# Turning a layer's eight late node tiles on VectorE instead of TensorE, with the features of every weight matrix taken in steps of four

### Which function is being tuned?

```python
def _sage_conv(x, src, dst, Wp, bp, Wl, bl, Wr):
    h = jax.nn.relu(x @ Wp.T + bp)
    agg = jax.ops.segment_sum(h[src], dst, num_segments=N)
    cnt = jax.ops.segment_sum(jnp.ones((src.shape[0],), x.dtype), dst, num_segments=N)
    agg = agg / jnp.maximum(cnt, 1.0)[:, None]
    return agg @ Wl.T + bl + x @ Wr.T

h = jnp.maximum(_layernorm(x), 0.0)
z = _relu_ln(_sage_conv(h, src, dst, Wp0, bp0, Wl0, bl0, Wr0), g0, be0)
z = _relu_ln(_sage_conv(z, src, dst, Wp1, bp1, Wl1, bl1, Wr1), g1, be1)
return x + _sage_conv(z, src, dst, Wp2, bp2, Wl2, bl2, Wr2)
```

### What was edited?

The late tiles are no longer loaded into `rows_in` and turned on TensorE. Two loads, of four tiles each, bring them from DRAM into `quads` with the 32-row blocks exchanged, as soon as VectorE has turned the last edge tiles out of that half; VectorE turns them, one ahead of the split, into the two buffers that the edge turns used. The split of the first three moves from the last four edge steps to the three steps ahead of them. VectorE's turn delivers features in steps of four, so Wr takes them in that order too, and with it the turns of the 213 node tiles that stay on TensorE, which now read every fourth element of a row. The second copies of gain and shift go.

```diff
 def blocks_turned_until(l, t):
-    return l * (EDGE_TILES - PE_TURNS) + t - PE_TURNS
+    return l * (EDGE_TILES - PE_TURNS + LATE) + t - PE_TURNS
...
 def late_turns(l, s):
-    first = LATE_TURNS * (s - (EDGE_TILES - GROUP))
-    return range(first, first + LATE_TURNS) if first >= 0 and late_count[l] else []
+    first = EDGE_TILES - GROUP
+    return [j for j in range(late_count[l]) if s == (first - XT_RING + j if j < XT_RING else first + (j - XT_RING) // 2)]
...
 def load_r(l):
     for k in range(K):
-        sp.dma_start(stage[:, k, :], weights[l]["Wr"][k * P:(k + 1) * P, :]
+        sp.dma_start(stage[:, k, :], weights[l]["Wr"].rearrange("(p k) n -> k p n", k=K)[k]
                      ).then_inc(r_loaded[k], DMA)
...
+def load_late_quads(l, h):
+    first = (product_count[l] + h * GROUP) * P
+    rows = node_x[first:first + GROUP * P, :].rearrange("(i q j) c -> j (i q) c", i=GROUP, q=QUADS)
+    sp.wait_ge(e_block_turned, blocks_turned_until(l, EDGE_TILES - (1 - h) * GROUP))
+    for a in range(QUADS):
+        sp.dma_start(quads[a * BLOCK:(a + 1) * BLOCK, h, :, :, :].rearrange("p i q c -> p (i q) c"),
+                     rows[:, :, a * P:(a + 1) * P]).then_inc(late_quads_loaded[h], DMA)
...
     if l:
         all_added(sp, EDGE_TILES * l)
-        sp.wait_ge(turned, late_turn_no(l - 1, LATE - 1) + 1)
+        for g in (GROUPS - 2, GROUPS - 1):
+            sp.wait_ge(e_quads_loaded[g % 2], quads_loaded(l - 1, g))
         for u in range(IN_RING):
             load_node(l, u)
...
     all_xn_stored(sp, l)
-    for j in range(LATE):
-        t = product_count[l] + j
-        last = (EDGE_TILES - IN_RING + j) // GROUP
-        sp.wait_ge(e_quads_loaded[last % 2], quads_loaded(l, last))
-        sp.dma_start(rows_in[:, j, :], node_x[t * P:(t + 1) * P, :]).then_inc(late_loaded[j], DMA)
+    for h in range(LATE // GROUP):
+        load_late_quads(l, h)
...
 # TensorE
-def by_feature_block(rows):
-    return rows.rearrange("p (k c) -> p k c", k=K)
-
 def by_feature_step(rows):
     return rows.rearrange("p (c k) -> p k c", k=K)

 def node_turn(l, t):
     u = unit_of[l][t]
     pe.wait_ge(n_xn, l * NODE_TILES + u + 1)
-    turn(by_feature_block(xn[:, u % XN_RING, :]), node_turn_no(l, t))
+    turn(by_feature_step(xn[:, u % XN_RING, :]), node_turn_no(l, t))
...
-def late_turn(l, j):
-    pe.wait_ge(late_loaded[j], DMA * (l + 1))
-    turn(by_feature_block(rows_in[:, j, :]), late_turn_no(l, j))
...
 for s in range(EDGE_TILES):
     g, i = s // GROUP, s % GROUP
-    for j in late_turns(l, s):
-        late_turn(l, j)
     if g + 1 < GROUPS:
         project(l, g + 1, i)
     edge_product(l, s)
...
 # ScalarE
 def late_xt_high(l, j):
-    c = late_turn_no(l, j)
-    act.wait_ge(turned, c + 1)
+    act.wait_ge(e_block_turned, late_blocks_turned_until(l, j + 1))
     if j == 0:
+        act.wait_ge(e_projected, EDGE_TILES * (l + 1) - GROUP)
+    if j == XT_RING:
         act.wait_ge(e_projected, EDGE_TILES * (l + 1))
     if j == 2 * XT_RING:
         act.wait_ge(e_product, EDGE_TILES * (l + 1) - GROUP)
-    S.activation(late_xt(True, j), bank[c % 2][:], ACT.Identity if l else ACT.Relu
+    S.activation(late_xt(True, j), edge_turned[:, j % 2].rearrange("p k c -> p (k c)"),
+                 ACT.Identity if l else ACT.Relu
                  ).then_inc(xt_high_done, 1)
...
 # VectorE
+def late_block_turn(l, j):
+    h, i = j // GROUP, j % GROUP
+    if i == 0:
+        dve.wait_ge(late_quads_loaded[h], QUADS * DMA * (l + 1))
+    if j >= 2:
+        dve.wait_ge(xt_low_done, late_no_of(l, j - 1))
+    V.transpose(edge_turned[:, j % 2].rearrange("p k (q j) -> p q k j", q=QUADS),
+                quads[:, h, i].rearrange("p q (i k) -> p q k i", k=K)).then_inc(e_block_turned, 1)
...
+        if s == EDGE_TILES - PE_TURNS:
+            late_block_turn(l, 0)
         for j in late_turns(l, s):
+            if j + 1 < LATE:
+                late_block_turn(l, j + 1)
             late_xt_low(l, j)
```

More of the change, by code:

```diff
@@ L40 @@
 LATE_OUT_AT = (-8, -6, -4, -2, 0)
-LATE_TURNS = 2
 WARM = 20
@@ L91, in sage_kernel @@
     assert GROUP_ROWS % 2 == 0 and XT_RING * K * P <= K * GROUP_ROWS
-    assert out.shape[0] == TABLE_ROWS and LATE == IN_RING and LATE_TURNS * GROUP == LATE
+    assert out.shape[0] == TABLE_ROWS and LATE == 2 * GROUP
     with ExitStack() as ctx:
@@ L127, in sage_kernel @@
         shift = sb("shift", [P, K], F32)
-        gain_p = sb("gain_p", [P, K], F32)
-        shift_p_of = sb("shift_p_of", [P, K], F32)
         shift_sum = sb("shift_sum", [P, D], F32)
@@ L293, in sage_kernel @@
         end_stored = sems("end_stored", OUT_RING)
-        late_loaded = sems("late_loaded", LATE)
+        late_quads_loaded = sems("late_quads_loaded", LATE // GROUP)
         late_product_done = sem("late_product_done")
@@ L356, in pe_turns_until @@
         def pe_turns_until(l):
-            return sum(product_count[i] + PE_TURNS + late_count[i] for i in range(l))
+            return sum(product_count[i] + PE_TURNS for i in range(l))
         def node_turn_no(l, n):
@@ L364, in edge_turn_no @@
             return pe_turns_until(l) + product_count[l] + t
-        def late_turn_no(l, j):
-            return pe_turns_until(l) + product_count[l] + PE_TURNS + j
         xt_no_of_turn = []
@@ L372, in sage_kernel @@
             xt_no_of_turn += [edge_no_of(l, t) for t in range(PE_TURNS)]
-            xt_no_of_turn += [late_no_of(l, j) for j in range(late_count[l])]
         def quads_loaded(l, g):
@@ L379, in blocks_turned_until, with late_blocks_turned_until @@
         def blocks_turned_until(l, t):
-            return l * (EDGE_TILES - PE_TURNS) + t - PE_TURNS
+            return l * (EDGE_TILES - PE_TURNS + LATE) + t - PE_TURNS
+        def late_blocks_turned_until(l, j):
+            return blocks_turned_until(l, EDGE_TILES) + j
         def node_dma(l, u, ring):
@@ L588, in _ @@
                     load_r(l + 1)
-                    for buf, name in ((gain, "g"), (shift, "be"), (gain_p, "gp"), (shift_p_of, "bep")):
+                    for buf, name in ((gain, "g"), (shift, "be")):
                         sp.dma_start(buf[:], weights[l + 1][name]).then_inc(affine_loaded, DMA)
@@ L601, in _ @@
                 all_xn_stored(sp, l)
-                for j in range(LATE):
-                    t = product_count[l] + j
-                    last = (EDGE_TILES - IN_RING + j) // GROUP
-                    sp.wait_ge(e_quads_loaded[last % 2], quads_loaded(l, last))
-                    sp.dma_start(rows_in[:, j, :], node_x[t * P:(t + 1) * P, :]).then_inc(late_loaded[j], DMA)
+                for h in range(LATE // GROUP):
+                    load_late_quads(l, h)
             all_added(sp, EDGE_TILES * LAYERS)
+            for g in (GROUPS - 2, GROUPS - 1):
+                sp.wait_ge(e_quads_loaded[g % 2], quads_loaded(LAYERS - 1, g))
             for j in range(LATE):
                 t = product_count[LAYERS - 1] + j
-                sp.wait_ge(turned, late_turn_no(LAYERS - 1, j) + 1)
                 sp.dma_start(rows_in[:, j, :], out[t * P:(t + 1) * P, :]).then_inc(end_loaded[j], DMA)
@@ L961, in _ @@
             for k in range(K):
-                act.dma_start(stage[:, k, :], weights[0]["Wr"][k * P:(k + 1) * P, :]).then_inc(r_loaded[k], DMA)
+                act.dma_start(stage[:, k, :], weights[0]["Wr"].rearrange("(p k) n -> k p n", k=K)[k]
+                              ).then_inc(r_loaded[k], DMA)
             act.wait_ge(eps_done, 1)
@@ L969, in high_r @@
                 if l:
-                    act.wait_ge(affine_loaded, 4 * DMA * l)
+                    act.wait_ge(affine_loaded, 2 * DMA * l)
                     act.wait_ge(e_projected, EDGE_TILES * l)
@@ L979, in high_p @@
                 S.activation(w_high("p", l)[:, k, :], stage[:, k, :], ACT.Identity,
-                             scale=gain_p[:, k:k + 1] if l else 1.0).then_inc(high_done["p"], 1)
+                             scale=gain[:, k:k + 1] if l else 1.0).then_inc(high_done["p"], 1)
             def high_l(l, k):
@@ L1029, in node_norm @@
                 elif l:
-                    act.wait_ge(xt_low_done, edge_no_of(l - 1, EDGE_TILES))
+                    act.wait_ge(xt_low_done, late_no_of(l - 1, LATE))
                 S.activation(xn[:, to, :], rows_in[:, slot, :], ACT.Identity, bias=off[:, slot:slot + 1],
@@ L1126, in low_of @@
             def low_of(m, l, k):
-                by = gain_p if m == "p" else gain
                 dve.wait_ge(high_done[m], K * l + k + 1)
                 V.scalar_tensor_tensor(out=w_low(m, l)[:, k, :], in0=stage[:, k, :],
-                                       scalar=by[:, k:k + 1] if l else 1.0,
+                                       scalar=gain[:, k:k + 1] if l else 1.0,
                                        in1=w_high(m, l)[:, k, :].bitcast(F32), op0=ALU.mult, op1=ALU.subtract
@@ L1146, in late_xt_low @@
             def late_xt_low(l, j):
```

(12 more changed lines are left out.)

### What did one profiled run look like?

One profiled execution on the slowest core, in us unless ns is written; L12 is line 12 of the kernel. 1 busy time (PEld: TensorE's weight loads), 2 busy tenths in 40 slices (PEclk: granted clock), 3 DMA queues, 4 the chain that ended last, 5 costly groups with the idle time before them and its releaser, 6 DMA issues.

```text
span 1461.5 us, 20831 instructions
## 1 busy us (share of the span) xinstructions
PE 1450.0 (99%) x6881; PEld 1185.8 (81%) x6881; DVE 1056.0 (72%) x2180; ACT 686.1 (47%) x1267; POOL 612.7 (42%) x532
## 2 busy tenths in 40 slices
PE   9999999999999999999999999999999999999999
PEld 7788888788888888888878888888888887788887
DVE  7999875877774687777587877568767657877752
ACT  5546552333323676776333333357666742333321
POOL 4774355577733000100434442324464464544221
PEclk9999999999999999999999999999999999999999
DMA  9899887877754879787687775389999987877635
GB/s 323 319 366 318 288 270 218 175 138 141 139 117 57 271 268 315 265 289 248 220 191 141 148 138 114 51 268 346 380 373 346 361 295 182 158 140 141 137 45 150
DMA packets 212454, 323.32 MB, mean 221 GB/s; under 512 B 28285, under 2 KB 77628, under 8 KB 211836
## 3 DMA queue, kind: packets, MB, share of 16 engines
q1 hardware_dynamic: 147900, 194.22, 41.5%
q0 software_dynamic: 29744, 64.57, 25.0%
q10 hardware_dynamic: 34704, 63.19, 11.9%
HBM read 136.55 MB, written 160.08 MB: 203 GB/s over the span
## 4 chain that ended last, share of the span: by engine, by line
PE 89%; DMA 4%; DVE 3%; issue 1%; SPq 1%; POOL 1%; ACT 1%; ACTq 0%; DVEq 0%; POOLq 0%
PE bank L822 13%; PE bank L823 13%; PE bank L824 13%; PE bank L912 7%; PE bank L913 7%; PE bank L914 7%; PE bank L804 7%; PE bank L891 7%; PE bank L892 7%; PE bank L893 7%; DMA rows_in<-x 1%; DMA residual<-x 1%; DMA rows_in<-node_z 1%; SPq L499 1%; DVE h_pre L1377 0%
## 5 line engine op out<-in xcount | busy, mean ns | idle before, releaser
L822 PE MATMUL bank<-w_high,h_low 128*128 128x512 f32 x876 | 362.8, 414 | 0.0
L823 PE MATMUL bank<-w_low,h_high 128*128 128x512 f32 x876 | 345.6, 395 | 0.0
L824 PE MATMUL bank<-w_high,h_high 128*128 128x512 f32 x876 | 342.6, 391 | 0.0
L1061 ACT ACTIVATE h_high<-h_pre 128x500 fp32r<-128x500 f32 x120 | 74.6, 622 | 401.8 <-DVE h_pre L1377 401.8
L695 POOL DMA_INDIRECT node_z<-rows_out,into_i x80 | 135.6, 1695 | 186.5 <-ACT rows_out L1074 154.9
L824 PEld LDWEIGHTS bank<-w_high,h_high 128*128 128x128 f32 x876 | 164.6, 188 | 37.7
L1140 DVE TENSOR_TENSOR h_low<-bank,h_high 128x512 fp32r<-128x512 f32 x146 | 100.7, 691 | 130.2 <-ACT h_high L995 125.7
L912 PE MATMUL bank<-w_high,h_low 128*125 128x512 f32 x480 | 190.9, 398 | 2.5 <-DVE h_low L1383 2.5
L913 PE MATMUL bank<-w_low,h_high 128*125 128x512 f32 x480 | 189.5, 395 | 0.0
L914 PE MATMUL bank<-w_high,h_high 128*125 128x512 f32 x480 | 189.1, 394 | 0.0
L822 PEld LDWEIGHTS bank<-w_high,h_low 128*128 128x128 f32 x876 | 165.1, 188 | 29.5 <-DVE h_low L1137 0.2
(11 more groups left out here) (123 smaller groups left out, 2271.7 us busy)
## 6 DMA issues: line engine op xcount, KB each, us to landing
node_x<-xn ACTq DMA_DIRECT2D x237, 256.0 KB, 4.1
rows_in<-node_z SPq DMA_DIRECT2D x158, 256.0 KB, 4.6
node_z<-rows_out SPq DMA_DIRECT2D x142, 256.0 KB, 3.4
key_row<-rows_in SPq DMA_DIRECT2D x384, 64.0 KB
out<-rows_out SPq DMA_DIRECT2D x79, 256.0 KB, 5.0
rows_in<-x SPq DMA_DIRECT2D x78, 256.0 KB, 5.0
residual<-x SPq DMA_DIRECT2D x78, 256.0 KB, 5.2
rows_in<-node_x SPq DMA_DIRECT2D x24, 256.0 KB, 6.0
```

Of the source, the lines that this page charges most:

```text
L822: nc.tensor.matmul(psum, low[:, k, :], w_high("r", l)[:, k, :], start=(k == 0), stop=False)
L823: nc.tensor.matmul(psum, high[:, k, :], w_low("r", l)[:, k, :], start=False, stop=False)
L824: last = nc.tensor.matmul(psum, high[:, k, :], w_high("r", l)[:, k, :], start=False, stop=(k == K - 1))
```

### How long did it take before?

| what | before |
|---|---|
| time, median of 3 executions (lowest to highest) | 1463.2 us (1460.45 to 1467.57) |
| the profiled execution: its own time; its span | 1463.27 us; 1461.5 us |
| TensorE matmuls busy | 1450.0 us (99%) |
| TensorE weight loads busy (beside the matmuls) | 1185.8 us (81%) |
| VectorE busy | 1056.0 us (72%) |
| ScalarE busy | 686.1 us (47%) |
| GpSimd busy | 612.7 us (42%) |
| granted TensorE clock | 1.00 of full speed |

### What was predicted before the run?

The prediction took TensorE to bound the kernel everywhere: 10.6 us saved on late turns minus 7.5 us added in node turns made 3.1 us less, about 1460 us, with a range of 1453 to 1467 us.

### Faster or slower?

New time over old: 1.0037, so close to no change.

The changed kernel takes 1469.12 us (median of 14 executions, 1468.34 to 1471.87) against 1463.41 us before (14 executions, 1460.45 to 1467.57). The ratio is 1.0037, with a 95% interval of 1.0029 to 1.0045: slower by 5.7 us, outside the range of the prediction and on the other side, though the 0.37% lies within the half per cent that it held likeliest.

A forecast was written before the change was run, and what follows sets the result against it.

The forecast's parts named there:

- the half per cent that it held likeliest: Whole kernel: a time within 0.5% of the kernel before, chance 0.69, against 0.20 for faster and 0.11 for slower.
- TensorE's stream decides: Whole kernel: TensorE, matmuls busy 1450.0 of 1461.5 us, sets the time, so only its instruction stream's gains and losses count.
- What reading every fourth feature costs: Turns of the 213 node tiles left on TensorE: about 9 ns for each of 852, some 7.5 us added.
- What the late turns were worth: Late tiles' turns removed from TensorE: 12 pairs at 0.88 us each, 10.6 us saved.
- The stated way to the other side: Node turns in groups of four: longer load overlaps less, 20 ns more for each of 852, 17 us; kernel about 1470 us.
- The other end: Node turns in groups of four: the longer weight load is wholly hidden, and the kernel takes 1452 us.

### Why was the prediction wrong?

**The main cause of the slowdown is where the buffers lie in SBUF, the core's on-chip memory.** The change drops the second copies of gain and shift, two buffers of 16 bytes a partition, so that all buffers declared behind them move. A node product is twelve matmuls, three for each of four blocks of features. Before, 156 of 217 products started a matmul every 0.229 us (called fast here) and the others every 0.233; with the buffers in the new places all took 0.233, which made the node products 5.2 us longer. That the places do it was shown both ways: the changed kernel with two unused buffers put in where the copies had stood took 1460.5 us instead of 1469.1, and the kernel before with its two buffers declared last, nothing else changed, took 1468.6 us against 1464.4 of its own comparison.

**That TensorE's stream decides held.** Its matmuls are busy 99% of the span in both kernels, and the difference of the spans, 5.1 us, is within 0.1 us the sum of three terms of TensorE: -8.3 in the edge stages, +8.3 in the turns of the node stages, +5.2 in the node products.

**What reading every fourth feature costs was nearly right.** The prediction took the longer weight loads to be mostly hidden and a node turn to cost some 9 ns more for each of its four blocks, 7.5 us in all. Measured were 8.3 us, 9.7 ns for each of 852 blocks, while the load itself went from 139 to 212 ns. With that reading order alone put into the kernel before, the turns of the node stages took 7.8 us more and the kernel 1470.1 us. The Trainium skill, "Advanced Engine Details and Errata", section "SBUF Cachelines", has lines of 16 bytes in SBUF and a penalty where each access falls on a line of its own; four fp32 elements are such a step, and the loads' 139 and 212 ns agree.

**What the late turns were worth was sized too high.** TensorE had turned the eight late node tiles of a layer in pairs, within the last edge steps. The prediction priced all twelve pairs at 0.88 us and took 10.6 us off; the edge stages became 8.3 us shorter. The first pair of each layer had stood in a gap: the last group of edge products needs VectorE's `h_low`, which ended at 456.56 us in layer 0 of the kernel before, and TensorE went on at 456.61, having turned late tiles until then. Without them it stands there 0.81 us, three times. The second pair of a layer gave the price, but the first was not on the path.

**The step that failed was to take the instructions that stay for unchanged in price.** The prediction counted only what TensorE's stream gains and loses, 10.6 us off and 7.5 us on, and held no term for the buffers that go, though the diff shows them going; the runs put 5.2 us in the node products there. Its two terms missed by 3.1 us more (8.3 for 10.6, and 8.3 for 7.5), so that as measured they cancel. The times say the same: with the buffers in the new places on both sides, the kernel before took 1.0033 of its comparison (1.0022 to 1.0045) and the changed one 1.0037 (1.0029 to 1.0045). With the old places kept, the changed kernel took 0.9979 of the time before (0.9968 to 0.9990), 3.1 us less, which is the size of the sum, but that agreement is luck: 207 of its 217 products are fast, for 156 before, and 51 more at 0.04 us each are about 2 us, an estimate from these counts.

**The stated way to the other side came out at nearly the right time, 1470 us, for a reason that did not occur.** It wanted 20 ns more a block in a group of four; a node turn took 0.39 us instead of 0.36, less than 10 ns a block. The other end, with the longer load wholly hidden, is 1452.6 us by the prediction's own terms (1463.2 - 10.6), where it says 1452.

**What stays open** is which place sets the rhythm, and how. The weights Wr, the moving operand of the node products, are declared ahead of the dropped buffers and did not move; the tiles' high and low parts (the stationary operand, the one that a weight load brings in), the identity and the normalised rows did. The projections, whose stationary operand did not move either, kept their spacing (0.227 us in both). So did the edge products, whose weights stayed and whose stationary operand moved: 0.2325 us in both, the mean of the gaps under 0.26. A stationary operand that moves is thus not enough by itself. No run moved one buffer alone, so the operands of the turns, or of the engines that work beside TensorE, are not ruled out, and addresses other than these two sets were not tried.

### What carries over to other kernels?

Where one engine is busy 99% of the span, compare the spacing of the instructions that the change does not touch, too: 2.84 and 2.88 us for the same twelve matmuls were the first sign here, and they cost 5.2 us, more than the 3.1 us that the prediction hoped to gain. A change that adds or drops SBUF buffers should be timed with the other buffers held in their places, by a dummy of the same size, before its idea is judged. And before pricing work that is removed, look at what the instruction behind it waits for: work that stands in a gap can be free, as the first pair of each layer was here.

### What was not expected of the hardware?

The node products that stand behind a turn have two steady rhythms, 0.229 and 0.233 us a matmul, with the granted clock at 1.00 in the kernels before and after, and a product keeps its own from the second matmul on. In the kernel before both occur, in order: about fifty products in a row are fast, and elsewhere one fast product is followed by two slow ones, again and again. With the buffers moved none of 217 is fast, whether the turns read blocks or steps. A shift of two 16-byte buffers was worth 4 to 9 us of 1465, as much as the largest term of the change.
